# Layer 0's expert bias from a table, and gate logs, outputs' scale and states at other places of a tick

**Profiler page.** The page is one execution under the profiler, slowest core; times in us unless marked ns, Lnnn a source line. Parts: engine busy times, 40 slices in busy tenths (PEclk is TensorE's granted clock), DMA queues, the critical chain, the costliest instruction groups (busy, mean ns, idle before and its releaser), DMA issues.

```text
span 1058.6 us, 22840 instructions
## 1 busy us (share of the span) xinstructions
PE 775.2 (73%) x8916; PEld 615.2 (58%) x8916; DVE 635.6 (60%) x1121; ACT 638.7 (60%) x1207; POOL 446.5 (42%) x461
## 2 busy tenths in 40 slices
PE   4846677999999997178763677787787777887660
PEld 3535565898888896055541444455666665665540
DVE  7775345666566543776576545465566567557427
ACT  4454345758657554556441434576888788788656
POOL 3166545134334436100003666223555565555522
PEclk9977688999999998578695878688998999899765
DMA  9611112011101111600001422200111111110062
GB/s 316 254 50 52 55 36 63 20 41 42 42 27 42 47 41 37 184 1 2 1 1 68 155 80 61 79 12 26 37 31 39 36 31 39 37 36 22 15 175 80
DMA packets 62364, 63.88 MB, mean 60 GB/s; under 512 B 7378, under 2 KB 52322, under 8 KB 62132
## 3 DMA queue, kind: packets, MB, share of 16 engines
q1 hardware_dynamic: 53300, 43.99, 14.3%
q0 software_dynamic: 8960, 18.43, 5.3%
HBM read 31.84 MB, written 30.55 MB: 59 GB/s over the span
## 4 chain that ended last, share of the span: by engine, by line
PE 46%; ACT 19%; DVE 18%; issue 10%; another core or an unknown queue 3%; DMA 1%; POOL 1%; SPq 1%; ACTq 0%; DVEq 0%
PE bank L466 5%; PE bank L742 4%; PE bank L689 4%; ACT arena L1158 4%; ACT L837 3%; PE bank L660 3%; DVE arena L1434 3%; PE bank L646 2%; PE bank L754 2%; ACT arena L1071 2%; PE bank L630 2%; PE bank L735 2%; PE bank L634 2%; PE bank L715 2%
## 5 line engine op out<-in xcount | busy, mean ns | idle before, releaser
L1795 POOL DMA_INDIRECT ys<-arena x152 | 162.0, 1065 | 221.6 <-ACT arena L1087 68.8
L1778 POOL DMA_INDIRECT xs<-arena x128 | 129.2, 1010 | 72.4 <-issue 32.9
L1158 ACT ACTIVATE arena<-bank 128x512 f32<-128x512 f32 x192 | 98.8, 599 | 86.7 <-PE bank L742 60.2
L1651 DVE TENSOR_REDUCE arena<-bank 128x2 bf16<-128x512 f32 (+1 forms) x192 | 119.1, 682 | 52.3 <-PE bank L715 46.3
L630 PE MATMUL bank<-arena 128*128 128x128 bf16 x608 | 119.9, 221 | 15.5 <-DVE arena L1460 8.6
L631 PE MATMUL bank<-arena 128*128 128x128 bf16 x608 | 119.7, 221 | 0.0
L632 PE MATMUL bank<-arena 128*128 128x128 bf16 x608 | 119.7, 221 | 0.0
L837 ACT ACT_TABLE_LOAD x72 | 92.4, 1283 | 1.3
L1639 DVE SCALAR_TENSOR_TENSOR arena<-arena,bank 128x512 bf16<-128x512 bf16 x64 | 46.2, 745 | 73.8 <-ACT arena L1131 63.0
L466 PE MATMUL bank<-arena 128*128 128x256 f32 x256 | 71.1, 436 | 5.3 <-DVE arena L1418 4.4
L630 PEld LDWEIGHTS bank<-arena 128*128 x608 | 60.6, 100 | 21.3 <-issue 16.9
(11 more groups left out here) (217 smaller groups left out, 1998.2 us busy)
## 6 DMA issues: line engine op xcount, KB each, us to landing
xs<-arena SPq DMA_DIRECT2D x19, 516.0 KB, 13.2
arena<-xs SPq DMA_DIRECT2D x38, 258.0 KB
arena<-ys SPq DMA_DIRECT2D x32, 256.0 KB, 5.1
arena<-in_MF SPq DMA_DIRECT2D x8, 512.0 KB
ys<-arena POOLq DMA_INDIRECT x152
arena<-in_x SPq DMA_DIRECT2D x8, 256.0 KB, 5.2
arena<-in_W SPq DMA_DIRECT2D x8, 256.0 KB
xs<-arena POOLq DMA_INDIRECT x128
```

Source lines behind the costliest of these rows:

```text
L1158: act(PT[kt_][:, i, gs[0]:gs[0] + len(gs), :], bank_of["s2", b, n, i][:, :].rearrange("p (g q) -> p g q", q=w), ACT.Exp, scale=8 ** -0.5). ...
L1651: red(negM[b % 2][:, u, 32 * i + gs[0]:32 * i + gs[0] + len(gs)], kv_, op=ALU.max, negate=True).then_inc(m_max.sem, 1)
L1778: eng.indirect_dma_start(xs[l][:, :], bass.IndirectOffsetOnAxis(ap=slot_i[l][:, m:m + 1], axis=0), xrow[:, t, :], None).then_inc(rows_move ...
L1795: eng.indirect_dma_start(ys[l][:, :], bass.IndirectOffsetOnAxis(ap=yid[g % 4][:, j:j + 1], axis=0), y[:, 128 * j:128 * j + 128], None).the ...
```

**Starting point.**

- median of 3 runs: 1066.3 us (1053.83 to 1068.53)
- the profiled execution's own time: 1060.5 us
- its span: 1058.6 us
- TensorE matmul / weight load busy: 775.2 us (73%) / 615.2 us (58%)
- VectorE / ScalarE / GpSimd busy: 635.6 us (60%) / 638.7 us (60%) / 446.5 us (42%)
- 180 to 415 us (235 us): TensorE / VectorE / ScalarE / GpSimd busy: 223.39 / 143.36 / 152.57 / 92.98 us
- granted clock, 200 to 415 us: 1.00
- bias matmul L634: x288, from 180.8 to 411.1 us
- `expert_up` L630 waits for the states, L1460, 180 to 412 us: 8.6 us in 10 waits, longest 2.2
- ScalarE's tanh L1035, 128x512: x36, 599 ns
- VectorE's product L1521, 128x512: x36, 690 ns

**Computes.**

```python
xn = _layernorm(x)
# layer 0, attention: gated linear attention, 4 heads, chunks of 64
gk = log_sigmoid(xn @ Wgk1 @ Wgk2 + bgk2) / 16
G  = cumsum(gk, within a chunk)
qg, k_intra, kg = q*exp(G)*scale, k*exp(-G), k*exp(G[last] - G)
o  = tril(qg @ k_intra.T) @ v + qg @ S;   S = S*exp(G[last]) + kg.T @ v
s  = (o * rsqrt(mean(o*o) + eps) * gnw * silu(xn @ Wg)) @ Wo
# layer 0, experts: 2 of 8 for each token
h  = xn @ W1[e].T + b1[e];   a, b = split(h)
f += ((a * sigmoid(b)) @ Wo.T + bo) * comb[e]
# layer 1: softmax attention (16 heads), 2 of 16 experts with tanh(mag) * cos(softplus(freq) + phase)
```

**Change tried.** The bias of layer 0's experts is no longer a fourth matmul on each tile. A table of the bias of each block, 72 columns for each quarter of 128 features, is made once by four matmuls from a one-hot of the blocks' experts, and ScalarE's tanh and VectorE's multiply add the column of their block; each works on 128 columns at a time for that. VectorE adds the 1 to the tanh in an operation of its own. From tick 7 on, the second gate matmul and the gate logs of tick t + 1 stand in part 2 of tick t, the mean of the squared outputs and the outputs' scale stand at the end of a tick and not at the head of the next, and in every tick VectorE's scan is cut in two halves with the states between them. The bias is loaded as 8 x 512, without its copies and without the selector.

```diff
+            def table0():
+                b = bank(("table", 0), routed[0].at(0))
+                eng.wait_ge(*routed[0].at(0, 21))
+                eng.wait_ge(*ld["b1"].at(0))
+                for c in range(4):
+                    i = mm(b[:, 72 * c:72 * c + 72], b1w[0:8, 128 * c:128 * c + 128], RS[0]["oh"][0:8, 0:72])
+                i.then_inc(tabled.sem, 1)
...
-            def queries_keys(b):
+            def queries_keys(b, half):
                 cols = slice(256 * b, 256 * b + 256)
-                for n in range(4):
+                for n in (2 * half, 2 * half + 1):
...
+                    if at(t - 4) and t <= OUTPUTS_EARLY:
                         output_means(t - 4)
-                    if at(t):
+                    if t < OUTPUTS_EARLY and at(t):
                         gate_out(t)
                     if at(t - 3):
                         key_values(t - 3)
@@ -567,9 +577,15 @@
                     if at(t - 3) and t < OUTPUTS_EARLY:
                         outputs(t - 3)
                     if at(t - 1):
-                        queries_keys(t - 1)
+                        queries_keys(t - 1, 0)
+                    if t + 1 >= OUTPUTS_EARLY and at(t + 1):
+                        gate_out(t + 1)
+                    if at(t - 1):
+                        queries_keys(t - 1, 1)
                     if at(t - 4):
                         project(t - 4)
+                    if at(t - 3) and t >= OUTPUTS_EARLY:
+                        output_means(t - 3)
...
-                        bank(("b", g, j // 2), f0_tanh.at(g, j // 2))
-                        bank(("a", g, j // 2), f0_h.at(g, j // 2))
+                        bank(("b", g, j // 2), f0_tanh.at(g, 2 * j + 3))
+                        bank(("a", g, j // 2), f0_h.at(g, 5 * (j // 2) + 4))
...
-                    i = mm(o, lo, b[:, 0, c4], start=False, stop=(l == 1))
-                    if l == 0:
-                        i = mm(o, b1r[:, 128 * c:128 * c + 128], b1s[:, bass.DynSlice(v * 128, 128)], start=False)
+                    i = mm(o, lo, b[:, 0, c4], start=False)
...
-                    if at(t - 4):
+                    if at(t - 4) and t <= OUTPUTS_EARLY:
                         outputs_scale(t - 4)
-                    if at(t):
+                    if t < OUTPUTS_EARLY and at(t):
                         gate_logs(t)
                 elif part == 1:
                     if at(t - 1):
@@ -1011,10 +1022,12 @@
                 else:
                     if at(t - 3):
                         outputs_squared(t - 3)
-                    if t in TICKS and t + 1 in TICKS[TICKS.index(t):TICKS.index(t) + 2]:
-                        table(EXP_LN)
+                    if t + 1 >= OUTPUTS_EARLY and at(t + 1):
+                        gate_logs(t + 1)
                     if at(t - 4):
                         attended(t - 4)
+                    if at(t - 3) and t >= OUTPUTS_EARLY:
+                        outputs_scale(t - 3)
...
-                    eng.wait_ge(*f0_h.at(g - 1, p))
+                    eng.wait_ge(*f0_h.at(g - 1, 5 * p + 4))
                 else:
                     eng.wait_ge(*routed[0].at(0))
-                act(thb[p], bank_of["b", g, p][:, :], ACT.Tanh, scale=0.5).then_inc(f0_tanh.sem, 1)
+                for m in range(4):
+                    o, n = slice(128 * m, 128 * m + 128), 72 * (2 + m % 2) + 4 * g + 2 * p + m // 2
+                    act(thb[p][:, o], bank_of["b", g, p][:, o], ACT.Tanh, bias=bt[:, n:n + 1], scale=0.5).then_inc(f0_tanh.sem, 1)
...
+            def table0():
+                b = bank_of["table", 0]
+                eng.wait_ge(*tabled.at(0))
+                cp(bt[:, 0:144], b[:, 0:144]).then_inc(routed[0].sem, 1)
+                ts(bt[:, 144:288], b[:, 144:288], 0.5, None, ALU.mult).then_inc(routed[0].sem, 1)
...
-            def decays(b):
-
-                e = bufE[b % 2]
+            def decays(b, half):
+
+                cs = slice(512 * half, 512 * half + 512)
                 if b == 0:
                     eng.wait_ge(*set_pool.at(0, 5))
                 eng.wait_ge(*decay.at(b, 1))
-                eng.tensor_tensor_scan(e, smask, e, 0.0, ALU.mult, ALU.add).then_inc(decay.sem, 1)
+                e = bufE[b % 2][:, cs]
+                eng.tensor_tensor_scan(e, smask[:, cs], e, 0.0, ALU.mult, ALU.add).then_inc(decay.sem, 1)
...
-                        decays(t - 1)
+                        decays(t - 1, 0)
                     if at(t - 3):
                         states(t - 3)
+                    if at(t - 1):
+                        decays(t - 1, 1)
...
             def hidden0(g, p):
-                eng.wait_ge(*f0_tanh.at(g, p))
+                t = thb[p]
+                eng.wait_ge(*f0_tanh.at(g, 4 * p + 3))
+                ts(t, t, 1.0, None, ALU.add).then_inc(f0_h.sem, 1)
                 if p == 0 and g >= 2:
                     eng.wait_ge(*down[0].at(g - 2))
                 elif p == 0:
                     eng.wait_ge(zeroed[0].sem, 16 * 9)
                     eng.wait_ge(zeroed[1].sem, 16 * 10)
-                stt(hb[g % 2][:, 512 * p:512 * p + 512], thb[p], 1.0, bank_of["a", g, p][:, :], ALU.add, ALU.mult).then_inc(f0_h.sem, 1)
+                    eng.wait_ge(*routed[0].at(0))
+                eng.wait_ge(*f0_h.at(g, 5 * p))
+                for m in range(4):
+                    o, n = slice(128 * m, 128 * m + 128), 72 * (m % 2) + 4 * g + 2 * p + m // 2
+                    stt(hb[g % 2][:, 512 * p + 128 * m:512 * p + 128 * m + 128], bank_of["a", g, p][:, o], bt[:, n:n + 1], t[:, o],
+                        ALU.add, ALU.mult).then_inc(f0_h.sem, 1)
...
-                                   ("wk", Wk, "Wk"), ("wvg", Wvg, "Wvg"), ("wo", Wo, "Wo"), ("gnw", gnw, "gnw"), ("b1", b1f, "b1"), ("sel", b1s, "sel"),
+                                   ("wk", Wk, "Wk"), ("wvg", Wvg, "Wvg"), ("wo", Wo, "Wo"), ("gnw", gnw, "gnw"), ("b1", b1w[0:8, :], "b1"),
```

More of the change, by code:

```diff
@@ L150, in build @@
         thb = [sb(512) for _ in range(2)]
-        b1f, b1r, b1s = sb(512), sb(512, BF16), sb(1024, BF16)
+        b1w = sb(512)
         hbf = sb(2048)
@@ L194, in build @@
         ld = {n: sig(f"ld_{n}", 16) for n in ("cst", "wq", "wk", "wvg", "rw0", "phase", "DN", "qk")}
-        ld["b1"] = ld["sel"] = ld["wo0"] = ld["bo"] = ld["wo"] = ld["gnw"] = sig("ld_ffn0", 96)
+        ld["b1"] = ld["wo0"] = ld["bo"] = ld["wo"] = ld["gnw"] = sig("ld_ffn0", 80)
         ld["gk1"] = ld["gk2"] = sig("ld_gates", 32)
@@ L205, in build @@
         stored = sig("stored_out")
-        set_pool, set_dve = sig("set_pool", 12), sig("set_dve", 17)
+        set_pool, set_dve = sig("set_pool", 12), sig("set_dve", 12)
         w1_hi, w1_lo = sig("w1_hi"), sig("w1_lo")
@@ L218, in build @@
         counted, counts = sig("counted", 4), sig("counts_moved", 4)
-        routed = (sig("routed0", 30), sig("routed1", 28))
+        routed = (sig("routed0", 33), sig("routed1", 28))
         tabled, routed_ones, routed_exp = sig("tabled"), sig("routed_ones"), sig("routed_exp")
@@ L223, in build @@
         silu, silu_done = sig("silu_mm"), sig("silu_done")
-        gate2, gate2_ln, decay = sig("gate2", 2), sig("gate2_ln", 4), sig("decay", 3)
+        gate2, gate2_ln, decay = sig("gate2", 2), sig("gate2_ln", 4), sig("decay", 4)
         pn, p_ends = sig("exp_decay", 2), sig("chunk_ends")
@@ L237, in build @@
         down, y_out = (sig("down0"), sig("down1")), (sig("y_out0"), sig("y_out1"))
-        f0_tanh, f0_h = sig("f0_tanh", 2), sig("f0_h", 2)
+        f0_tanh, f0_h = sig("f0_tanh", 8), sig("f0_h", 10)
         f1_act, f1_relu, f1_phase, f1_soft = sig("f1_act", 4), sig("f1_relu", 2), sig("f1_phase", 2), sig("f1_softplus", 2)
@@ L309, in walk @@
                     do["route_end"](0)
+                if t == 2:
+                    do["table"]()
             do["begin"](0)
@@ L430, in route_end @@
                 if l == 1:
-                    b = bank(("table", l), routed[l].at(0, 22))
+                    b = bank(("table", 1), routed[l].at(0, 22))
                     eng.wait_ge(*routed[l].at(0, 21))
@@ L622, in expert_up @@
                         eng.wait_ge(*(w1_lo.at(7) if l == 0 else mf_lo.at(7)))
-                        if l == 0:
-                            eng.wait_ge(*set_dve.at(0))
-                v = which[l, g, j]
                 for c in range(4):
@@ L825, in nothing @@
                 pass
-            walk({"setup": nothing, "set_gates": nothing, "set_later": nothing, "norm": norm, "norm_end": norm_end, "gla": gla, "route": route, "route_end": route_end, "silus": silus, "scatter": nothing, "w1": nothing,
+            walk({"setup": nothing, "set_gates": nothing, "set_later": nothing, "norm": norm, "norm_end": norm_end, "gla": gla, "route": route, "route_end": route_end, "table": table0, "silus": silus, "scatter": nothing, "w1": nothing,
                   "turn": turn, "ffn0": ffn0, "mha_begin": all_banks, "join": nothing, "last_join": nothing, "mha1": mha1, "mha2": mha2,
```

(20 more changed lines are left out.)

**Estimate beforehand.** TensorE was taken to bound the stretch from 180 to 411 us. Pairs win 6.5 us and light ticks 3.6, full ticks give back 2: about 8 us plus a little at the start, so 1055 us, range 1040 to 1066.

**After the run.** The edit hardly moved the run time (+0.42%).

The change makes the kernel 0.4% slower: 1065.37 us median against 1059.56 for the kernel before (42 runs each), ratio 1.0042 with a 95% interval of 1.0026 to 1.0058, or 4.4 us.

The account below looks back on a forecast made before the run.

Parts of the forecast that it names:

- Removing the matmuls frees 16 us of TensorE.: Layer 0's expert groups, 180 to 411 us: 288 bias matmuls removed, starting 0.056 us apart, free 16 us of TensorE.
- Neither is the bound by itself, but both lengthen the way from a matmul to its free bank.: Each half group: four tanh add about 0.45 us on ScalarE, five operations instead of one some 0.5 us on VectorE.
- The forecast's way to a slower kernel: ScalarE bounds all 13 ticks, each product frees its bank 2 us late, 18 groups add 36 us: 1091 us; slower, chance 0.05.
- A full tick goes from 17.2 to 17.7 us, since the high-half copy stands behind logs and scale.: Full ticks: copy 1.5 us later, TensorE at the bank 1.3 us sooner, waiting about 2 us; five ticks give back 2 us.
- Each pair of a tick and a group without one wins 1.3 us.: Five pairs of a tick and a group without one among layer 0's groups each win about 1.3 us, 6.5 together.
- The last light ticks win 3.6 us.: The last three light ticks of the gated attention win 1.2 us each, 3.6 together.
- A little at the start.: At the kernel's start 0.5 MB less is loaded, which wins a little; no size given.
- The scan cut in two did what was said of it: VectorE: half a scan ahead of the states instead of 2.28 us brings them 1.1 us forward; such waits total 8.6 us.

**Why the prediction was wrong.**

The prediction was a gain of about 8 us, to 1055 us; the kernel became 4.4 us slower. Its 1065.37 us lie at the upper end of the stated 1040 to 1066 and within 2% of before, the likeliest of the three outcomes, but the forecast was a gain. In what follows the stretch is the time from the first expert matmul to the last down product of layer 0 (234.7 us before, 241.5 after), and a full tick is a tick between two others, from the transpose of one group's rows to the next (17.10 us before, 17.88 after). By the time ratios the outcome adds up from three parts: without the bias matmuls, and with nothing else changed, the kernel gains 5.8 us; the moves take 3.7 of that back; and the split of tanh and product into pieces of 128 columns costs 6.6 us.

The main cause is the split. Its 6.6 us are the ratio 1.0042 of the whole change less the 0.998 of a kernel with the moves but with neither split nor bias, times 1060 us, give or take 3 us by the two intervals. In the stretch it is 9.8 us by the traces (8.8 without a drop of the clock that only one of the two has); part of the difference between 9.8 and 6.6 is the start of the stretch, which comes 1.7 us earlier in the whole change. With nothing moved the split costs more: 11.4 us of the stretch, and 1.0074 against 0.9945 of the time.

- **Removing the matmuls frees 16 us of TensorE.** Right as an amount, and the prediction did not book all of it. Left out with nothing else changed, they bring the kernel 5.8 us (0.9945 of before), the stretch 6.8 us. A full tick keeps 17.0 us of 17.1, because two chains that don't hold the matmuls were already nearly as long: high-half copy, low half, scan, states; and high-half copy, scale, logs, table load, first tanh. TensorE's waits in it grow from 0.50 to 1.14 us.
- **"Neither is the bound by itself, but both lengthen the way from a matmul to its free bank."** This is the step that failed: it was said and then entered no term of the sum. Both operations stand in loops that set the pace. Four tanh take 1.14 us against 0.60, and VectorE's add and four multiplies 0.42 + 1.13 us against 0.69, 0.86 more where 0.5 was put. With the bias from the table and nothing moved, a full tick takes 17.7 us against 17.0 with the bias left out: 0.55 for the tanh before the first transposes of keys, 0.16 for the product before the second. In the order of the change, one product of 512 columns again (without its bias) takes 4.8 us off the stretch (ratio 0.9999). The four tanh are left with the other 5.0, of which about 1 us is the clock drop; no run has the split product with a single tanh. The forecast's way to a slower kernel named these operations too, but at 36 us, with ScalarE as the bound of every tick. It isn't that: in the full tick read above ScalarE still waits 3.4 us for TensorE.
- **A full tick goes from 17.2 to 17.7 us, since the high-half copy stands behind logs and scale.** Right in the mechanism: the copy is 1.0 us late (1.5 was put), and TensorE's wait for the states goes from 0.50 to 1.73 us (about 2 was put). That the whole tick measured 17.88 is in part luck. The order alone, without split and bias, makes 17.32 us, and the split that the forecast left out brings the other 0.56. The moves with the old matmuls make the kernel 9.9 us slower (1.0093), and without matmuls and bias 3.7 us (0.998 against 0.9945).
- **Each pair of a tick and a group without one wins 1.3 us.** It won 0.06: 24.31 us (270.35 to 294.66) against 24.37 (272.04 to 296.41). With the bias matmuls left out and nothing else changed the same pair takes 23.65 us, with the moves as well 23.81, so the split takes the last 0.5. The late high-half copy also hits here: a group that follows a tick waits 1.14 us for the transpose's bank, a wait that wasn't there before.
- **The last light ticks win 3.6 us.** These are the last ticks among the groups, where the attention's pipeline runs out. From the transpose at 360.71 (361.17 after) to the last down product it took 54.7 us before and 57.0 after: 2.3 us lost. The same piece takes 52.2 us with the bias matmuls left out, 53.9 with the moves as well, and 54.9 in the whole change with one product of 512 columns. So the freed matmuls bring 2.5 us here, the moves take 1.7 (the copy is 1.65 us late in these ticks) and the split 3.1, of which the product 2.1.
- **A little at the start.** The first expert matmul comes at 175.5 to 178.6 us in the four kernels with the small bias load and at 178.4 to 181.6 in the four with the old one, means of 177.0 and 179.9. That is about 3 us won, by few profiles; what of the start brings it wasn't tried apart.

The scan cut in two did what was said of it: the table with nothing moved made the kernel slower (1.0074), the table with only the scan cut is level with before (1.0). It doesn't shorten a full tick, though: with the table and without the other moves TensorE no longer waits for the states in a full tick, but 1.57 us for the first tanh, and the tick stays at 17.7 us.

The Trainium skill, "ScalarE: Activation LUTs", section "What ACT_TABLE_LOAD costs", gives an activation whose bias is a column about 280 ns plus 0.833 ns a column, with 93 ns of overlap back to back. For four of 128 columns that is an estimate of 1.27 us; this case's trace shows 1.14 us. Either is about twice the 0.60 us of the single one.

One thing is open. In the old order the table alone measures 1.0074 (1.0037 to 1.0111), above the whole change's 1.0042, though its stretch is 2.2 us shorter. The intervals overlap. In its profile 649.8 us pass from the end of the stretch to the end of the kernel, against 641.5 in the whole change, in code that is the same in both; why isn't known. Whether the moves help or harm beside the table is thus told only by the kernel with the table and the cut scan alone (ratio 1.0, 0.9971 to 1.0029; stretch 238.1), which is ahead of the whole change (1.0042, 1.0026 to 1.0058; 241.5) by little more than the noise.

**What to carry to other kernels.**

Taking work off the busiest engine pays only until the next chain is the longest, and an engine that is 95% busy can hide chains that are nearly as long: add up each loop from a buffer's writing to its release and reuse, and see by how much TensorE leads it. When work moves from a matmul into the readers of its bank, what each reader takes longer is paid in every release of that bank. Put one large operation against several small ones by their measured time back to back, and give each a term in the sum, even on an engine that is 65% busy.

**What the runs showed of the hardware.**

TensorE's granted clock fell in the middle of the dense stretch, after waits of 1.6 to 2.7 us. In the kernel with the table and the cut scan (stretches view; the clock is the value behind POOL's):

```profile
256.00:258.00 2.00, 1.04 (x40) 0.78 (x43) 0.94 (x3) 2.00 (x9) 0.17 (x1) 1.00 0.40 97
258.00:260.00 2.00, 1.84 (x38) 1.35 (x36) 1.97 (x8) 2.00 (x3) 0.20 (x1) 0.62 0.27 77
260.00:262.00 2.00, 2.00 (x33) 1.83 (x32) 0.37 (x2) 0.80 (x2) 0.00 (x0) 0.53 0.01 4
262.00:264.00 2.00, 2.00 (x18) 1.96 (x17) 1.56 (x4) 1.46 (x5) 0.00 (x0) 1.00 0.00 0
```

```profile
256.96 0.66 PE L491 MATMUL bank<-arena 128*128 128x128 f32 x4 [1.57 <-ACT arena L1042]
...
258.67 1.12 PE L491 MATMUL bank<-arena 128*128 128x128 f32 x4 [0.16 <-DVE arena L1536]
```

From 258.5 us to nearly 262 it is 0.5, the 1.2 GHz level, beginning 1.5 us behind the wait of 1.57 us. The second group of transposes takes 1.12 us where it otherwise takes 0.66, and the tick 19.11 us where the same tick elsewhere in the loop takes 17.7. Other ticks with the same wait keep the full clock, so the wait alone doesn't decide it, and that it is the cause isn't shown.

Seven of the eight profiles have such drops within the stretch, each behind a wait of 1.6 to 2.7 us; the kernel with the moves and without bias has none, with waits of up to 2.3 us. The kernel before has one at 186 to 189 us, and the one with its bias matmuls left out one from 184 us on, both in the first tick. The whole change has one at 197 to 200 us, 0.2 us behind a wait of 2.34 us, in a tick of 19.48 us. The kernel without a drop spends 0.6 us more in that tick than in its full ticks, so of the 1.6 us above 17.88 about 1.0 is the drop's. In the table kernel with nothing moved a drop at 282 us, behind a wait of 2.28 us, cost nothing: the tick took 19.58 us, the ticks in the same place of the loop 19.77 and 19.79, since TensorE there waited less for the first tanh instead. The measured prices are thus 0 to 1.5 us, and comparisons of single stretches are uncertain by as much.
